# Two attention and expert layers on one core: routing the tokens inside the attention and scattering their rows to regions per expert

## The chip, the cores and the metric

One Trainium2 chip, one of its cores. The metric is the time on the device of one execution in microseconds (us), the median over runs.

## The reference

The input is x with 4 batches of 512 tokens of 128 numbers, and a context of 77 rows for each batch. Two layers follow each other. Each adds cross attention with 16 heads, and then a layer of experts, of which every token uses two of eight:

```python
x = x + tanh(g_xattn[l]) * xattn(layernorm(x), ctx)
x = x + tanh(g_ffn[l]) * ffn(layernorm(x))
# ffn: logits = x @ router; probs = softmax(logits); the two largest of 8 experts
#      h = gelu(x @ w1[e] + b1[e]);  y = h @ w2[e] + b2[e];  out = sum of prob * y
# w1[e]: 128 x 512, w2[e]: 512 x 128; all in float32
```

The second layer's attention also adds a bias from positions and a mask, and its softmax has 1 added to the denominator.

## The kernel before

Everything is written by hand for five engines (PE, DVE, ACT, POOL, SP), each with its own program in order, and semaphores between them. The 2048 tokens are 16 tiles of 128. A layer runs in three stages.

**Attention** (`attention(l)` on each engine) is a pipeline over tiles t. In PE's step t stand the scores of tile t+1 (L813), transposes of the probabilities of tile t (L841), the values and the denominator of tile t-1 (L858) and the output product of tile t-2 (L866). ACT's step has the exp (L645) and copies of the transposes (L667); DVE's has the maximum (L1115), the subtraction (L1123), the division (L1129) and the residual (L1139), which for tile t-3 comes in DVE's step t. PSUM bank 7 is passed from one user to the next (`take_bank7`). After tiles 4b+3 are added, DVE measures mean and variance (`norm_xm`), POOL refines the inverse root by twelve small instructions (L239 to L243) and writes the normalised rows (L247, `finish_xm`). In layer 0 POOL works on the keys of layer 1 and on the positions first (L494 to L505), after ACT has split them (L656, L660).

**Routing** (`routing(l)`) comes when the attention is over. PE transposes the 16 normalised tiles (L828) and makes logits (L940); DVE picks the two experts for all tiles at once and counts; PE ranks every token within its expert (L957, L961). The 4096 choices are laid out in 39 slots of 128 rows, each slot with one expert. The inverse table (which token stands in which row of which slot) comes from one-hot tables by DVE (L1253 to L1259) and POOL (L545) and 32 products (L971). The normalised rows go to DRAM by tiles of their own order (`xnd`, L410).

**Experts** (`experts(l)`): for slot s POOL gathers 128 rows by an indirect DMA (L538, ring of 8), PE transposes them (`x_turn`, L991), makes the up product (`up`, L1000) from a copy of the expert's w1 by ACT (L697), DVE adds the bias (L1309), ACT applies gelu (L688), PE makes the down product (`down`, L1010), DVE adds the second bias (`finish`, L1319), and POOL scatters the rows to `yd` (L558). PE's order is x_turn(s+3), up(s+2), down(s). Both weights and the biases of all experts lie in SBUF (4.6 MB a layer). At the end the rows are read back and combined (`combine`, L421, L1351).

## Time and profile before

| | us |
|---|---|
| median of 3 runs | 508.65 |
| lowest, highest | 507.34, 511.01 |
| the profiled execution | 510.15 |
| its span, first to last instruction | 508.3 |

| engine | busy us | share of the span | instructions |
|---|---|---|---|
| PE | 379.1 | 75% | 3796 |
| DVE | 342.6 | 67% | 857 |
| ACT | 244.0 | 48% | 441 |
| POOL | 269.4 | 53% | 347 |

The shares are averages over stages with different limits. In the trace the start lasts until 23.6 us, attention of layer 0 until 114, its routing until 147, its experts until 245, and layer 1 begins with its first scores at 265 and ends its experts at 493. A row of the timeline has the start, the duration, the engine, the line, the tiles written and read, and in brackets how long the engine was idle before it and what ended that. PEld is the weight load of PE, which overlaps its matmuls. Merged rows (x8) have one duration for the group.

### The profile page before, as it was taken

What the parts mean: (1) busy time and instruction counts of PE and PEld (TensorE: products, weight loads), DVE (VectorE), ACT (ScalarE), POOL (GpSimd) and SP (SyncE); (2) the same over time, 40 slices, a digit from 0 to 9 for tenths busy, and PEclk for the clock granted to TensorE, in tenths of its full rate; (3) what the DMA queues carried; (4) which work ended last, traced back from release to release, by engine and by line L of the source; (5) the groups of instructions that cost most, each with busy time, mean ns of one, the idle gap of its engine ahead of it and who ended that gap; (6) DMA issues with size and microseconds to landing.
All of it is one profiled execution on the core that took longest, in us unless ns stands there. A gap on an engine that the chain in (4) does not pass through costs nothing.

```text
span 508.3 us, 12239 instructions
## 1 busy us (share of the span) xinstructions
PE 379.1 (75%) x3796; PEld 316.9 (62%) x3797; DVE 342.6 (67%) x857; ACT 244.0 (48%) x441; POOL 269.4 (53%) x347
## 2 busy tenths in 40 slices
PE   5688898975249988888078999898812998889850
PEld 3266676755149977787045776676711998887740
DVE  2978999968956544444498899987678564444425
ACT  2659975640036654443244566646101565544414
POOL 3399488440267777777137404224004677777750
PEclk9969999995559999999667999989755799999985
DMA  5432202087011111111690221400100111111217
GB/s 168 88 27 54 63 8 60 5 328 171 1 36 52 46 47 48 47 47 41 186 360 7 58 55 32 104 24 3 43 0 10 48 53 51 46 45 48 51 39 229
DMA packets 44076, 35.97 MB, mean 71 GB/s; under 512 B 19275, under 2 KB 37984, under 8 KB 43488
## 3 DMA queue, kind: packets, MB, share of 16 engines
q1 hardware_dynamic: 38528, 25.31, 17.8%
q0 software_dynamic: 4992, 9.32, 6.6%
q10 hardware_dynamic: 512, 0.77, 0.5%
q8 instruction: 25, 0.41, 0.3%
q14 instruction: 19, 0.16, 0.1%
HBM read 21.91 MB, written 8.26 MB: 59 GB/s over the span
## 4 chain that ended last, share of the span: by engine, by line
PE 28%; DVE 21%; issue 18%; POOL 12%; DMA 8%; ACT 7%; SPq 4%; DVEq 1%; POOLq 0%; ACTq 0%
POOL arenaA L538 8%; PE PS L841 6%; PE PS L1000 5%; PE PS L858 5%; PE PS L1010 4%; SPq L356 3%; DVE arenaA L1259 3%; POOL yd L558 3%; DMA yd<-arenaB,sidx 2%; DMA arenaA<-xnd,gidx 2%; ACT arenaA L667 2%; ACT arenaB L645 2%; DVE arenaB L1129 2%; PE PS L866 2%; DMA arenaA<-yd 2%
## 5 line engine op out<-in xcount | busy, mean ns | idle before, releaser
L538 POOL DMA_INDIRECT arenaA<-xnd,gidx x78 | 76.0, 975 | 35.0 <-issue 20.7
L558 POOL DMA_INDIRECT yd<-arenaB,sidx x78 | 78.5, 1007 | 26.7 <-issue 22.0
L1000 PE MATMUL PS<-arenaB,arenaA 128*128 128x128 f32 x624 | 89.1, 289 | 2.4 <-DVE arenaB L1303 1.8
L688 ACT ACTIVATE arenaB<-arenaB 128x512 f32<-128x512 f32 x78 | 49.1, 630 | 85.3 <-DVE arenaB L1309 79.9
L1010 PE MATMUL PS<-W,arenaB 128*128 x624 | 86.8, 283 | 0.2
L1000 PEld LDWEIGHTS PS<-arenaB,arenaA 128*128 128x128 f32 x624 | 79.2, 199 | 5.7 <-DVE arenaB L1303 2.8
L667 ACT ACTIVATE arenaA<-PS 103x384 f32<-103x384 f32 x128 | 56.3, 488 | 45.4 <-PE PS L841 44.3
L1010 PEld LDWEIGHTS PS<-W,arenaB 128*128 128x128 f32 x624 | 75.5, 191 | 2.4 <-issue 0.8
L697 ACT ACTIVATE arenaA<-W 128x512 f32 x78 | 49.1, 630 | 41.3 <-DVE xofi L1277 34.6
L841 PE MATMUL PS<-cst,arenaB 128*103 128x128 f32 x384 | 58.8, 292 | 8.5 <-ACT arenaA L667 6.0
L1309 DVE TENSOR_TENSOR arenaB<-PS,BB 128x512 f32<-128x512 f32 x78 | 53.9, 691 | 9.1 <-PE PS L1000 9.0
L841 PEld LDWEIGHTS PS<-cst,arenaB 128*103 128x103 f32 x384 | 48.0, 178 | 16.9 <-issue 13.6
L1303 DVE COPY arenaB<-PS 128x128 f32<-128x128 f32 x78 | 22.7, 292 | 46.6 <-PE PS L1000 25.1
L1115 DVE TENSOR_REDUCE mx<-PS 128x8 f32<-128x616 f32 x64 | 48.1, 793 | 6.2 <-PE PS L813 2.9
L1319 DVE TENSOR_TENSOR arenaB<-PS,BB 128x128 f32<-128x128 f32 x78 | 22.7, 291 | 43.3 <-DMA yd<-arenaB,sidx 35.1
L1123 DVE TENSOR_TENSOR arenaB<-PS,mx 128x616 f32<-128x616 f32 x64 | 47.9, 790 | 0.1
L645 ACT ACTIVATE arenaB<-arenaB 128x616 f32<-128x616 f32 x64 | 42.5, 716 | 5.6 <-DVE arenaB L1123 5.4
L991 PE MATMUL PS<-cst,arenaA 128*128 128x128 f32 x78 | 24.6, 315 | 26.6 <-DMA arenaA<-xnd,gidx 25.3
L813 PE MATMUL PS<-kaug,qaug 96*128 96x308 f32 (+1 forms) x128 | 36.2, 387 | 10.8 <-DVE arenaB L1123 4.8
L239 POOL TENSOR_TENSOR misc<-misc 128x4 f32<-128x4 f32 (+2 forms) x27 | 5.4, 199 | 69.1 <-DVE misc L1070 67.5
L247 POOL TENSOR_SCALAR XM<-X,misc 128x128 f32<-128x128 f32 x48 | 38.1, 794 | 4.6
L1129 DVE RECIPROCAL arenaB<-PS 128x128 f32<-128x128 f32 x32 | 30.5, 953 | 4.2 <-PE PS L858 3.4
(143 smaller groups left out, 535.6 us busy)
## 6 DMA issues: line engine op xcount, KB each, us to landing
W<-in_w SPq DMA_DIRECT2D x4, 2048.0 KB, 10.5
qaug<-arenaA SPq DMA_DIRECT2D x72, 64.0 KB, 2.0
arenaA<-yd SPq DMA_DIRECT2D x16, 256.0 KB, 4.6
xnd<-XM SPq DMA_DIRECT2D x8, 256.0 KB, 3.4
arenaA<-xnd,gidx POOLq DMA_INDIRECT x78, 2.5
yd<-arenaB,sidx POOLq DMA_INDIRECT x78, 2.3
X<-in_x SPq DMA_DIRECT2D x4, 256.0 KB, 4.2
BB<-in_b SPq DMA_DIRECT2D x2, 512.0 KB, 14.2
```

The lines of the kernel that those rows point to most:

```text
L538: pool.indirect_dma_start(GX[:, s % RING, :], None, xnd[l], bass.IndirectOffsetOnAxis(ap=gidx[:, s:s + 1], axis=0))\
L558: pool.indirect_dma_start(yd[l], bass.IndirectOffsetOnAxis(ap=sidx[:, s:s + 1], axis=0), Yb[:, s % 4, :], None, bounds_check=TOPK * B * Q - 1,
L645: act.activation(Pr[:, t % 2, 2 * hf:2 * hf + 2, 0:GK], Dm[:, hf, :, :], ACT.Exp)\
L667: act.activation(PT[:, t % 2, NC3 * g:NC3 * g + NC3, :], bank(4 + m % 2)[0:CH, 0:NC3 * P].rearrange("p (c q) -> p c q", c=NC3), ACT.Copy). ...
L688: act.activation(ge[:, c % 4, :], hb[:, c % 2, :], ACT.Gelu_apprx_tanh)\
L697: act.activation(W1s[:, c % 4, :], W1[:, bass.ds(e, F)], ACT.Copy)\
L841: last = pe.transpose(bank(4 + m % 2)[0:CH, P * c:P * c + P], Pr[:, t % 2, g, CH * c:CH * c + CH], ident)
L1000: last = pe.matmul(bank(2 + c % 2)[:, P * n:P * n + P], W1s[:, c % 4, P * n:P * n + P], XT[:, c % 2, :], start=True, stop=True)
L1010: last = pe.matmul(bank(6 + c % 2)[:, 0:D], ge[:, c % 4, P * n:P * n + P], W2[:, bass.ds(at[c] + n * D, D)], start=(n == 0), stop=(n == FC ...
L1115: dve.tensor_reduce(m, s, AX.X, ALU.max).then_inc(sem("dve_chain"), 1)
L1123: dve.tensor_tensor(Dm[:, hf, :, :].rearrange("p g (j k) -> p g j k", j=JH), s, m.unsqueeze(3).to_broadcast([P, 2, JH, KV]), ALU.subtract)\
L1309: dve.tensor_tensor(hb[:, c % 2, :].rearrange("p (n q) -> p n q", n=FC), bank(2 + c % 2).rearrange("p (n q) -> p n q", n=FC), BB[:, bass.d ...
```

## The change

The separate routing stage goes. The tiles are now routed in six groups (units) of 4, 4, 2, 2, 2 and 2 tiles while the attention runs. For a unit u with step r = first tile + tiles + 2, the raw rows are transposed in PE's step r (`raw_turn`), the logits come in step r+1, the experts are chosen in DVE's step r+2 (`choose`, by the max and max_index instructions), PE ranks them in its step r+2 (`place`), and DVE makes the row numbers in its step r+3 (`rank`). The logits use a router whose mean is taken out, so they need no normalised rows. POOL still refines the inverse root, and ACT now writes the normalised rows, once for each of the two choices, with the token's number behind them (`apply`, in ACT's step r+1 for the first three units). POOL scatters these rows, 8 or 4 indirect DMAs a unit and 32 a layer, into a DRAM table `xd` that has a region for each expert (`scatter_rows`, `dispatch`). The table (9 MB) is cleared by seven DMAs that ACT issues in layer 0 (`clear_rows`).

In the experts, SP loads each slot's rows (128 x 129) from the region by an ordinary DMA, and each slot's w1 with both biases (128 x 644, 322 KB) into a ring of six (`slot_loads`); the weights' load waits until slot s-6 has finished. The gathers and ACT's w1 copies are gone, w1 and the biases no longer lie in SBUF, and only w2 is loaded ahead. DVE gets two small instructions a slot that make the row numbers for the scatter (`row_ids`). The mask of layer 1 is prepared in the experts of layer 0, after slot 4.

```diff
+SW = F + FC + D
+WRING = 6
 SLOTS = B * Q * TOPK // P + E - 1
+ROW = D + 1
+REGION = B * Q
+UNITS = ((0, 4), (4, 4), (8, 2), (10, 2), (12, 2), (14, 2))
+NU = len(UNITS)
...
+        def route_step(u):
+
+            return UNITS[u][0] + UNITS[u][1] + 2
...
+            def slot_loads(l):
+
+                sp.wait_ge(sem("soff_ready"), l + 1)
+                for s in range(SLOTS):
+                    e = sp.value_load(soff[0:1, 1, s:s + 1], min_val=0, max_val=(E - 1) * SW)
+                    if s >= WRING:
+                        sp.wait_ge(sem(f"y_ready{l}"), s - WRING + 1)
+                    sp.dma_start(WS[:, s % WRING, :], w1b[l][:, bass.ds(e, SW)]).then_inc(sem(f"ws_in{s % WRING}"), 16)
+                    if s == 0:
+                        sp.wait_ge(sem(f"xd_in{l}"), 16 * PAIRS)
+                    r = sp.value_load(soff[0:1, 2, s:s + 1], min_val=0, max_val=E * REGION + (E - 1) * P)
+                    if s >= RING:
+                        sp.wait_ge(sem(f"xT_ps{l}"), s - RING + 1)
+                        sp.wait_ge(sem(f"sid_ready{l}"), s - RING + 1)
+                    sp.dma_start(XS[:, s % RING, :], xd[bass.ds(r, P), :]).then_inc(sem(f"xs_in{s % RING}"), 16)
...
+            def finish_xm(l, u):
+
+                guesses[0] += 1
+                pool.wait_ge(sem("guess_ready"), guesses[0])
+                t0, n = UNITS[u]
+                newton(pool, link, t0, n)
+                link(pool.tensor_tensor(rstd[:, 2, t0:t0 + n], mv[:, t0:t0 + n, 0], rstd[:, 0, t0:t0 + n], ALU.mult))
+                pool.tensor_scalar(rstd[:, 2, t0:t0 + n], rstd[:, 2, t0:t0 + n], -1.0, None, ALU.mult)\
+                    .then_inc(sem(f"scale_ready{l}"), 1)
+                apart(f"scale_ready{l}", u + 1)
+
+            def scatter_rows(l, u):
+
+                if l == 0 and u == 0:
+                    pool.wait_ge(sem("xd_clear"), 16 * ZPARTS)
+                pool.wait_ge(sem("dest_ready"), NU * l + u + 1)
+                pool.wait_ge(sem("xr_ready"), NU * l + u + 1)
+                t0, n = UNITS[u]
+                for t in range(t0, t0 + n):
+                    for k in range(TOPK):
+                        pool.indirect_dma_start(xd, bass.IndirectOffsetOnAxis(ap=dest[:, t, k:k + 1], axis=0),
+                                                XR[:, t, k, :], None).then_inc(sem(f"xd_in{l}"), 16)
+
+            def dispatch(l):
+
+                for u in range(NU):
+                    if u < NU - 2:
+                        finish_xm(l, u)
+                    if u == NU - 3:
+                        finish_xm(l, u + 1)
+                    scatter_rows(l, u)
...
-                def gather(s):
-                    pool.indirect_dma_start(GX[:, s % RING, :], None, xnd[l],
-                                            bass.IndirectOffsetOnAxis(ap=gidx[:, s:s + 1], axis=0))\
-                        .then_inc(sem(f"gath{s % RING}"), 16)
-
-
-                pool.wait_ge(sem(f"ohhi_ready{l}"), 1)
-                for half in range(2):
-                    pool.tensor_tensor(*tk_product(half)).then_inc(sem(f"ohtk{l}"), 1)
-                    apart(f"ohtk{l}", half + 1)
-                pool.wait_ge(sem(f"gidx_ready{l}"), 1)
-                pool.wait_ge(sem(f"xnd_in{l}"), 16 * B)
-                pool.wait_ge(sem(f"resid{l}"), NT)
-                for s in range(RING):
-                    gather(s)
-                pool.wait_ge(sem(f"sidx_ready{l}"), 1)
+                    pool.wait_ge(sem("xd_in0"), 16 * PAIRS)
+                    finish_norm(TPB, TPB, "xn_pool")
+                    apart("xn_pool", B)
+                    finish_norm(2 * TPB, NT - 2 * TPB, "xn_pool")
+                    apart("xn_pool", 2 * (B - 1))
+
+                dispatch(l)
+
                 for s in range(SLOTS):
-                    if s + RING < SLOTS:
-                        pool.wait_ge(sem(f"xT_ps{l}"), s + 1)
-                        gather(s + RING)
+                    pool.wait_ge(sem(f"sid_ready{l}"), s + 1)
...
+            def apply(l, u):
+
+                t0, n = UNITS[u]
+                if u == NU - 1:
+                    act.wait_ge(sem("scale_own"), l + 1)
+                else:
+                    act.wait_ge(sem(f"scale_ready{l}"), u + 1)
+                if u == 0:
+                    act.wait_ge(sem("ids_ready"), 1)
+                for t in range(t0, t0 + n):
+                    last = act.activation(XR[:, t, :, 0:D], X[:, t, :].unsqueeze(1).to_broadcast([P, TOPK, D]),
+                                          ACT.Identity, bias=rstd[:, 2, t:t + 1], scale=rstd[:, 0, t:t + 1])
+                last.then_inc(sem("xr_ready"), 1)
...
+                    if l == 0 and ZPART * t < ZROWS:
+                        clear_rows(t)
+                    if l == 0 and t == 1:
+
+                        act.wait_ge(sem("rwc_ps"), 1)
+                        act.activation(rwc[:, :, :].rearrange("p l e -> p (l e)"), bank(7)[:, 0:LAYERS * E], ACT.Copy)\
+                           .then_inc(sem("rwc_ready"), 1)
+                    for u in range(NU - 2):
+                        if t == route_step(u):
+                            raw_copy(l, u)
+                        if t == route_step(u) + 1 and u < NU - 3:
+                            apply(l, u)
...
+            def raw_turn(l, u):
+
+                t0, n = UNITS[u]
+                pe.wait_ge(sem(f"resid{l}"), t0 + n)
+                if route_step(u) < NT:
+                    take_bank7(l)
+                    reader[l] = ("raw_ready", NU * l + u + 1)
...
+                if route_step(u) + 2 < NT:
+                    take_bank7(l)
+                    reader[l] = ("rank_done", NU * l + u + 1)
...
+                    for u in range(NU):
+                        if t == route_step(u) + 2:
+                            place(l, u)
+                        if t == route_step(u) + 1:
+                            logits(l, u)
+                        if t == route_step(u):
+                            raw_turn(l, u)
...
+            def choose(l, u):
+
+                t0, n = UNITS[u]
+                dve.wait_ge(sem("lg_ps"), NU * l + u + 1)
+                dve.tensor_copy(L[:, t0:t0 + n, :], logit_bank(u)[:, 0:E * n].rearrange("p (i e) -> p i e", e=E))\
+                   .then_inc(sem("lg_read"), 1)
+                dve.wait_ge(sem("lg_read"), NU * l + u + 1)
+                for t in range(t0, t0 + n):
+                    last = dve.max(top[:, t, :], L[:, t, :])
+                link(last)
+                for t in range(t0, t0 + n):
+                    last = dve.max_index(pick[:, t, :], top[:, t, :], L[:, t, :])
...
+            def rank(l, u):
+
+                t0, n = UNITS[u]
+                dve.wait_ge(sem("place_ps"), NU * l + u + 1)
+                held = where[:, 0:n * TOPK * E].rearrange("p (i k e) -> p i k e", i=n, k=TOPK)
+                at = place_bank(u)[:, 0:E * n].rearrange("p (i e) -> p i e", e=E)
+                dve.tensor_tensor(held, at.unsqueeze(2).to_broadcast([P, n, TOPK, E]), chosen[:, t0:t0 + n, :, :],
+                                  ALU.mult).then_inc(sem("rank_done"), 1)
+                dve.wait_ge(sem("rank_done"), NU * l + u + 1)
+                with nc.allow_low_precision(reason="row numbers, whole and below 2**15"):
+                    dve.tensor_reduce(dest[:, t0:t0 + n, :], held, AX.X, ALU.add).then_inc(sem("dest_ready"), 1)
...
+                    for u in range(NU):
+                        if t == route_step(u) + 3:
+                            rank(l, u)
+                        if t == route_step(u) + 2:
+                            choose(l, u)
+                        if t == route_step(u):
+                            norm_xm(l, u)
...
+                divide(l, NT - 2)
+                choose(l, NU - 3)
+                divide(l, NT - 1)
+                residual(l, NT - 2)
+                norm_xm(l, NU - 2)
+                rank(l, NU - 3)
+                residual(l, NT - 1)
+                choose(l, NU - 2)
+                norm_xm(l, NU - 1)
+                rank(l, NU - 2)
+                choose(l, NU - 1)
+                rank(l, NU - 1)
...
+                dve.tensor_copy(soff[:, 2, :], offs[0:1, 1, :]).then_inc(sem("soff_ready"), 1)
...
+                def row_ids(s):
+                    dve.wait_ge(sem(f"xs_in{s % RING}"), rows_in(l, s))
+                    link(dve.copy_predicated(rowid[:, s:s + 1], valid[:, s:s + 1], XS[:, s % RING, D:ROW]))
+                    dve.tensor_copy(sidx[:, s:s + 1], rowid[:, s:s + 1]).then_inc(sem(f"sid_ready{l}"), 1)
```

On ACT, in layer 0 at the end of step 6 and in steps 7 and 8, there stood before (L594 the copy of the transposed x, L645 exp, L667 copies, L610 a copy of the queries):

```order
L594 ACTIVATE xnT<-PS 128x512 [waits xt_ps0]
L645 ACTIVATE arenaB<-arenaB 128x2x308 [waits pt_ps0,sub0] x2
L667 ACTIVATE arenaA<-PS 103x384 [waits pt_ps0,o_ps0]
L667 ACTIVATE arenaA<-PS 103x384 [waits pt_ps0] x3
L645 ACTIVATE arenaB<-arenaB 128x2x308 [waits pt_ps0,sub0] x2
L610 ACTIVATE arenaA<-PS 128x512 [waits qa_in0,q_ps0]
L667 ACTIVATE arenaA<-PS 103x384 [waits pt_ps0,o_ps0]
```

and now (L718, L696 and L615 are those copies, exp and the x copy; L655 clears, L648 is `raw_copy`, L668 `apply` of unit 0):

```order
L615 ACTIVATE xnT<-PS 128x512 [waits xt_ps0]
L655 DMA xd<-maskw 128x4x516
L648 ACTIVATE arenaA<-PS 128x512 [waits raw_ps]
L696 ACTIVATE arenaB<-arenaB 128x2x308 [waits pt_ps0,sub0] x2
L718 ACTIVATE arenaA<-PS 103x384 [waits pt_ps0,o_ps0]
L718 ACTIVATE arenaA<-PS 103x384 [waits pt_ps0] x3
L668 ACTIVATE XR<-X,misc 128x2x128 [waits ids_ready,scale_ready0]
L668 ACTIVATE XR<-X,misc 128x2x128 x3
L696 ACTIVATE arenaB<-arenaB 128x2x308 [waits pt_ps0,sub0] x2
L631 ACTIVATE arenaA<-PS 128x512 [waits qa_in0,q_ps0]
```

The rows of unit 0 stand ahead of the exp of tile 8 (the second L696) and wait for `scale_ready0`, which POOL signals.

On POOL, in layer 0 after the last normalised rows of the attention, there stood before (L545 the one-hot product, L538 gather, L558 scatter):

```order
L247 TENSOR_SCALAR XM<-X,misc 128x128 [waits pool_chain] x4
L545 TENSOR_TENSOR arenaA<-arenaA,cst 128x16x39 [waits ohhi_ready0,xm_ready0]
L545 TENSOR_TENSOR arenaA<-arenaA,cst 128x16x39 [waits ohtk0]
L538 DMA arenaA<-xnd,gidx 128x128 [waits xnd_in0,resid0,gidx_ready0,ohtk0]
L538 DMA arenaA<-xnd,gidx 128x128 x7
L538 DMA arenaA<-xnd,gidx 128x128 [waits xT_ps0,sidx_ready0]
L558 DMA yd<-arenaB,sidx 4096x128 [waits y_ready0]
```

and now, at the end of `finish_xm` of unit 1 and the start of that of unit 2 (L508 is the scatter to `xd`):

```order
L256 TENSOR_TENSOR misc<-misc 128x4 [waits pool_chain]
L494 TENSOR_TENSOR misc<-misc 128x4 [waits pool_chain]
L495 TENSOR_SCALAR misc<-misc 128x4 [waits pool_chain]
L508 DMA xd<-XR,dest 17408x129 [waits xr_ready,dest_ready,scale_ready0]
L508 DMA xd<-XR,dest 17408x129 x7
L252 TENSOR_TENSOR misc<-misc 128x2 [waits guess_ready]
L253 TENSOR_TENSOR misc<-misc 128x2 [waits pool_chain]
```

The eight scatters of unit 1 stand between the two, and the signal for `scale_ready0` of unit 2 comes after them.

On PE, in layer 0 at the end of step 12, there stood before (L841 transposes, L813 scores of the next tile):

```order
L841 MATMUL PS<-cst,arenaB 103x128 [waits pt_ready0,exp0]
L841 MATMUL PS<-cst,arenaB 103x128 x2
L841 MATMUL PS<-cst,arenaB 103x128 [waits pt_ready0]
L841 MATMUL PS<-cst,arenaB 103x128 x2
L813 MATMUL PS<-kaug,qaug 128x308 [waits sub0]
L813 MATMUL PS<-kaug,qaug 128x308
```

and now (L874 transposes; L943 to L949 `place` of unit 1, L913 `raw_turn` of unit 2, L856 the scores of tile 14):

```order
L874 MATMUL PS<-cst,arenaB 103x128 [waits pt_ready0]
L874 MATMUL PS<-cst,arenaB 103x128 x2
L943 MATMUL PS<-chosen,trib 128x32 [waits resid0,before_ready,chosen]
L943 MATMUL PS<-chosen,trib 128x32
L945 MATMUL PS<-before,onesb 128x40
L949 MATMUL PS<-chosen,onesb 128x32 x2
L949 MATMUL PS<-chosen,onesb 128x24 x2
L949 MATMUL PS<-chosen,onesb 128x16 x2
L949 MATMUL PS<-chosen,onesb 128x8 x2
L913 MATMUL PS<-cst,X 128x128 [waits rank_done,resid0]
L913 MATMUL PS<-cst,X 128x128
L856 MATMUL PS<-kaug,qaug 128x308 [waits sub0]
```

Between the transposes of tile 12 and the scores of tile 14 there are now two waits, for the residual of tile 9 and for DVE's `rank` of unit 1.

## Rows read from the trace of the kernel before

**Rows 1.** Busy time by stretch: layer 0's routing, layer 0's experts.
```profile
core 0: us, PE busy (x) PEld busy (x) DVE busy (x) ACT busy (x) POOL busy (x), PEclk, DMA share, GB/s
118.00:147.00 29.00, 7.60 (x63) 5.75 (x62) 24.32 (x62) 3.87 (x6) 7.70 (x6) 0.50 0.21 53
147.00:243.00 96.00, 85.33 (x661) 79.24 (x661) 46.77 (x116) 47.23 (x76) 72.18 (x73) 0.98 0.17 47
```

**Rows 2.** Timeline in layer 0's experts, late: start us, duration us, engine, line.
```profile
229.51 1.01 POOL L558 DMA_INDIRECT yd<-arenaB,sidx  x1 [0.30 <-issue]
...
230.83 0.97 POOL L538 DMA_INDIRECT arenaA<-xnd,gidx  x1 [0.30 <-issue]
...
231.20 0.14 PEld L991 LDWEIGHTS PS<-cst,arenaA 128*128 128x128 f32 x1 [0.88 <-DMA arenaA<-xnd,gidx]
```

**Rows 3.** Timeline, the same experts early: PE's transpose, DVE.
```profile
152.71 0.14 PEld L991 LDWEIGHTS PS<-cst,arenaA 128*128 128x128 f32 x1
...
154.61 0.14 PEld L991 LDWEIGHTS PS<-cst,arenaA 128*128 128x128 f32 x1
...
153.87 0.29 DVE L1303 COPY arenaB<-PS 128x128 f32<-128x128 f32 x1 [0.43 <-issue]
```

**Rows 4.** Timeline, the last slot's result and the first read after it.
```profile
241.48 0.29 DVE L1319 TENSOR_TENSOR arenaB<-PS,BB 128x128 f32<-128x128 f32 x1 [0.93 <-PE PS L1010]
...
245.28 2.02 SPq L421 DMA_DIRECT2D arenaA<-yd  x4
```

**Rows 5.** Timeline, layer 0 from the last residual to the first up product.
```profile
113.80 0.35 DVE L1139 SCALAR_TENSOR_TENSOR X<-PS,tg,X 128x128 f32<-128x128 f32 x1 [0.58 <-PE PS L866]
...
147.62 1.70 PE L1000 MATMUL PS<-arenaB,arenaA 128*128 128x128 f32 x7
```

**Rows 6.** Timeline of POOL in layer 0: positions, then the first norm.
```profile
64.77 4.54 POOL L501 TENSOR_TENSOR W<-W 32x2048 f32<-32x2048 f32 x1 [8.37 <-ACT W L660]
...
77.09 4.54 POOL L505 TENSOR_TENSOR pos<-W 32x2048 fp32r<-32x2048 f32 x1
...
81.70 0.20 POOL L239 TENSOR_TENSOR misc<-misc 128x4 f32<-128x4 f32 x1
...
85.20 0.80 POOL L247 TENSOR_SCALAR XM<-X,misc 128x128 f32<-128x128 f32 x1
```

**Rows 7.** Timeline, layer 0: exp of tiles 8 and 14, scores of tile 13.
```profile
71.12 1.32 ACT L645 ACTIVATE arenaB<-arenaB 128x616 f32<-128x616 f32 x2
...
90.04 0.81 PE L813 MATMUL PS<-kaug,qaug 96*128 96x308 f32 x4
...
99.30 1.32 ACT L645 ACTIVATE arenaB<-arenaB 128x616 f32<-128x616 f32 x2
```

**Rows 8.** Timeline, layer 1: scores of tiles 6, 7, 13; exp 14; first up.
```profile
297.79 0.39 PE L813 MATMUL PS<-kaug,qaug 128*128 128x308 f32 x1
...
302.45 0.38 PE L813 MATMUL PS<-kaug,qaug 128*128 128x308 f32 x1
...
304.03 0.38 DVE L1060 BATCH_NORM_AGGREGATE misc<-misc 128x2 f32<-128x6 f32 x4
...
336.26 0.39 PE L813 MATMUL PS<-kaug,qaug 128*128 128x308 f32 x1
...
346.27 1.32 ACT L645 ACTIVATE arenaB<-arenaB 128x616 f32<-128x616 f32 x2
...
395.52 0.85 PE L1000 MATMUL PS<-arenaB,arenaA 128*128 128x128 f32 x3
```

**Rows 9.** DMA issues: tiles, queue, count, KB each, median us to landing.
```profile
qaug<-arenaA SPq DMA_DIRECT2D x72, 64.0 KB, 2.0
arenaA<-yd SPq DMA_DIRECT2D x16, 256.0 KB, 4.6
xnd<-XM SPq DMA_DIRECT2D x8, 256.0 KB, 3.4
```

**Rows 10.** Timeline of SP's queue: 32 small issues in a row.
```profile
82.47 20.09 SPq L393 DMA_DIRECT2D kaug<-scratch  x32
```

624 lines of the change are left out of this document (278 added, 346 removed).

## Prediction

> **What bounds the kernel now.** I read the busy time by stretch first, then the timeline of each stage for the engine that is late in it, and the list of DMA issues last, for what a load or a scatter takes until it has landed. The experts show PE busy 85.3 of 96 us, yet POOL sets their later part: a scatter and a gather stand on it for each slot, 1.01 and 0.97 us with 0.30 of issue ahead of each, which is 2.58 us a slot, and PE's transpose waits 0.88 us for a gather [rows 1, 2]. Early in the stage, while gathers lie ready in the ring, PE turns a new slot every 154.61 - 152.71 = 1.90 us without a wait [rows 3]. From the first up product at 147.62 to the last result at 241.48 are 39 slots and the two by which `up` runs ahead: 93.86 / 41 = 2.29 us on average [rows 4, 5]. The routing is the other stage that the change goes for. From the last residual at 113.80 to the first up product at 147.62 pass 33.8 us, in which DVE is busy most and PE hardly, at a granted clock of 0.50 (1.2 GHz, against 0.98 in the experts) [rows 1, 5]. Attention steps take about 4.6 us, as 302.45 - 297.79 in layer 1 [rows 8].
>
> **The new order makes a ring of waits.** ACT's `apply` of unit u stands in the middle of its attention program and waits for `scale_ready`, which POOL gives from `finish_xm`. POOL does this only after the scatters of unit u-1, and those wait for `dest`, which DVE makes from a step of the attention that itself needs ACT. Queued behind ACT's wait is the exp of the next tile, for which PE and DVE wait with everything else.
>
> **Layer 0, first wait.** POOL's work on positions still comes first. It starts at 64.77 and its last product, of 4.54 us, starts at 77.09 and ends at 81.63; the first norm's twelve small instructions run from 81.70 to 85.20, 0.29 each [rows 6]. With two more, unit 0's scale is ready at 85.8. `apply` writes four tiles; ACT takes 0.66 for 616 elements [rows 7], so I take 0.40 for 256 and 1.6 in all (bounds 0.8 and 2.6). ACT also issues seven clearing DMAs of 0.63 each, by SP's 32 issues in 20.09 us [rows 10], and has the raw copy: I carry 2.0 us of it (bounds 0 and 4). The exp of tile 8 then starts at 89.4 where it was 71.12 [rows 7]: **+18.3 us**. Nothing covers this, since all work of the later tiles stands behind it.
>
> **Layer 0, second wait.** `place` of unit 0 costs 1.0 on the way, the logits of unit 1 0.9, and `apply` of unit 1 1.5 (estimates from 0.1 us for a small instruction, 4 in 0.38 [rows 8], and its waits). The scores of tile 13 go from 90.04 [rows 7] to 90.04 + 18.3 + 3.4 = 111.7. `dest` of unit 1 stands in DVE's step 13: `choose` of ten small instructions with its waits 1.35, the norm 1.45, a step of 4.6, rank 0.8, so 8.1 after, at 119.8. Its eight scatters cost (1.01 + 0.97) / 2 + 0.30 = 1.29 each [rows 2], 10.4, and `finish_xm` of unit 2 has 14 small instructions, 4.2: `scale_ready` comes at T2 = 134.4. The exp of tile 14, which stands behind that wait, starts at 135.2 instead of 99.30 [rows 7]; ACT idles about 9 us ahead of it. PE's own new wait, for `rank` of unit 1, ends at 119.8 and lies under this one.
>
> **Layer 0, the tail.** From T2: `dest` of unit 2 a step and 0.5 later, +5.1; four scatters, +10.3; `finish_xm` of unit 3, +14.4; the guess for unit 4 from DVE, +16.4, and its finish, +20.6; twelve scatters of 1.29, +36.1; a landing, +37.5 = 171.9. The slot table on DVE is ready near T2 + 29 and hidden. SP then reads two registers a slot (0.2 each, an estimate between nothing and the 0.63 of an issue) and issues two DMAs of 0.6 each. 64 KB land in 2.0 us on that queue [rows 9], and PE turns three slots before its first up product, so 3.2 + 2 x 1.9 = 7.0. First up product at 178.9 against 147.62 [rows 5]: **+31.3 us**.
>
> **Layer 1** has no positions work, so the first wait hardly binds. Ahead of the scores of tile 13 stand the raw turn with its bank wait 1.35, logits 0.9, `apply` 0.7, choose and place 2.2, logits 0.9: +6.0 on 336.26 [rows 8] (bounds 3 and 9). Then as before: `dest` of unit 1 at 350.4, + 10.4 + 4.2 = 364.9 for T2, where the exp of tile 14 was at 346.27, + 37.5 + 7.0 = 409.4 against 395.52 [rows 8]: **+13.9 us**, and 1.0 for products at the low clock after the long idle.
>
> **Experts.** POOL has 1.29 us a slot left and drops out, so PE's 1.90 is late next, unless SP is. SP's program is in order: the load of rows for slot s stands behind the weights' load of s, which waits until slot s-6 is finished, and PE turns slot s in step s-3. Between lie two periods: 2p = 0.75 (the result and its signals) + 0.6 issue + 0.4 registers + landing. With the 2.0 of a 64 KB load p is 1.9, with 2.6 behind 322 KB of weights it is 2.2; with the 3.4 of a 256 KB transfer [rows 9] 2.6. DVE gets two small instructions, 0.3 us with their wait, where it is busy 46.8 of 96 us and stands idle 0.43 ahead of a copy [rows 1, 3]: hidden, and up to 0.3 a slot (12 us a layer) if they stand in the chain. I take p = 2.1, between the two lower ends: 39 x (2.29 - 2.10) = 7.4 gained. The last scatter goes without a backlog; from the last result to the first read pass 3.8 us now [rows 4], of which I take off 1.1. So **-8.5 us a layer**, with the ends -16.3 at 1.90 and +11 at 2.6. The masks, three instructions of 1232 elements at 1.3 each by ACT's rate [rows 7], stand on DVE after slot 4 of layer 0: **+2.5** (bounds 0 and 4).
>
> **Sum.** 510.15 for the profiled execution + 31.3 + 13.9 + 1.0 - 17.0 + 2.5 = 541.9. The median of the runs lies 1.5 under the profiled execution (508.65), and I forecast 541.
>
> **A rule against the change.** The new scatters run while DVE is at its densest. In the experts a scatter takes 1.01 us and a gather 0.97, with DVE busy half the time [rows 1, 2]; nothing there is stretched. If DVE held POOL's work on a scatter for the 0.75 us of a 616-wide instruction, 20 scatters of each chain would cost 15 us a layer, 30 in all, and the time would be 571. The Trainium skill, "SBUF — State Buffer", section "Who interferes with whom", states such a mechanism: the port that VectorE shares with GpSimd is an exclusive lock, and a DMA that looks stalled by VectorE is one whose descriptors GpSimd makes. By that rule the forecast is too low; the rows above bear it out for none of the scatters beside DVE's present work.
>
> **Rivals.**
> *The waits are hidden and it is faster.* If POOL had the scales ready in time (its scatters much shorter than 1.29, positions done earlier), only DVE's added work would stand in the attention, 7.3 us a layer. After the last residual: one finish 4.2, twelve scatters 15.5, landing 1.4 and the first loads 7.0, less 1.0 of overlap, are 27.1, against 33.8 less 0.3 [rows 5]: -6.4. Experts at 1.90 give -16.3. 510.15 + 2 x (7.3 - 6.4 - 16.3) + 2.5 = 482. For it: the experts' gain is real. Against: order and rows 6 put the first scale at 85.8 whatever the scatters cost.
> *The waits are shorter.* If the 0.30 of issue is no part of the pace of scatters in a row, 24 of them in a chain save 7.2 a layer; with experts at 1.95 another 5.9: 541 - 26 = 515. Between it and the forecast I price it at 518.
> *SP bounds the experts.* Slower than before, and slower than forecast: the order of waits on one queue puts the landing of rows on the path. It decides from a landing over 2.1 us, where p passes 1.90. At 3.4 the two layers lose 11 each instead of gaining 8.5: 580. The rows are a quarter of such a transfer, so I price it at 566.
> *The routing is not off the path at all.* The change says that it routes during the attention; if the scatters of the last units end the stage as above, it does so only for the first. This is part of the forecast.
>
> **How the numbers follow.** The forecast's case (525 to 556) 0.50; shorter waits 0.16; SP-bound experts (556 to 582) 0.15; the held port 0.05; hidden waits 0.14. The range 512 to 572 leaves out the hidden case and the upper end of two others, a little under 2 in 10. A difference of 1% (5 us) is about what a measurement of this kernel can tell from none. Faster by more: 0.12 of the hidden case. Within 1%: its other 0.02 and 0.05 of the shorter waits. Slower: the remaining 0.81.
>
> **What would show it.** In the changed profile, layer 0: ACT idle for about 15 us ahead of `apply` of unit 0, ended by POOL; the exp of tile 8 near 89. In both layers ACT idle for about 9 us ahead of `apply` of unit 2, released by a POOL chain that follows eight scatters at 1.29 us. The first up products near 179 and, from the first scores of layer 1, as far behind them as +14. In the experts PE's transposes wait for SP's rows with a period near 2.1. It is wrong if ACT never waits for POOL there, if the scatters' pace is below 1 us or above 1.6, or if the period is 1.9 or over 2.3; and wrong as a whole under 514.

## The result and the profile after

The changed kernel takes 569.41 us in the median of 4 runs (562.97 to 577.76), against 509.74 for the kernel before in 4 runs (507.34 to 511.01): a ratio of 1.114 with a 95% interval of 1.110 to 1.119. It is 11% slower. The ratio, like all ratios below, leaves out runs over 1.5% above the fastest of their kernel, here the one of 577.76. The forecast was 541, slower, with a range to 572. The profiled execution has a span of 569.2 us against 508.3, 60.9 more.

The engines' line of the page, and of its 40 slices the bytes moved:

```profile
PE 377.7 (66%) x3800; PEld 315.7 (55%) x3800; DVE 353.6 (62%) x1135; ACT 213.5 (38%) x399; POOL 238.1 (42%) x371
...
GB/s 194 46 196 148 245 167 1 90 21 210 20 24 91 179 161 192 198 203 195 59 294 3 58 10 67 40 75 25 14 20 57 105 161 192 187 180 183 193 42 222
```

PE and ACT have no more to do than before; DVE has 11 us more and POOL 31 less. So the 61 us are time in which engines wait. The last row shows where the new loads run: in the experts the traffic is 161 to 203 GB/s, where it was about 40 to 53.

The first up product and the last result, of layer 0 and then of layer 1, from the timeline of PE and DVE (rows 4, 5 and 8 are their counterparts):

```profile
187.67 2.56 PE L1062 MATMUL PS<-arenaB,arenaA 128*128 128x128 f32 x11
...
281.66 0.29 DVE L1388 TENSOR_TENSOR arenaB<-PS,arenaA 128x128 f32<-128x128 f32 x1 [0.64 <-PE PS L1072]
...
454.68 1.70 PE L1062 MATMUL PS<-arenaB,arenaA 128*128 128x128 f32 x7
...
550.85 0.29 DVE L1388 TENSOR_TENSOR arenaB<-PS,arenaA 128x128 f32<-128x128 f32 x1 [0.64 <-PE PS L1072]
```

| stage | before | after | difference | forecast |
|---|---|---|---|---|
| start to first up product, layer 0 | 147.62 | 187.67 | +40.1 | +31.3 |
| experts of layer 0 | 93.86 | 93.99 | +0.1 | -7.4 for the slots, +2.5 for the masks |
| combining, attention and routing to the first up product, layer 1 | 154.04 | 173.02 | +19.0 | +13.8 (13.9 and 1.0, less 1.1 behind the last result) |
| experts of layer 1 | 94.29 | 96.17 | +1.9 | -7.4 |
| last result to the end | 18.5 | 18.4 | -0.1 | -1.1 |

(The last result of layer 1 stood at 489.81 before.) The two stages that lose lost more than forecast. The experts were to give back 14.8 us in their slots, and the masks to take 2.5 of it; together they came out 2.0 longer.

**The attention.** ACT's timeline, layer 0 and the last row layer 1: L668 is `apply`, L696 exp (they answer to [rows 7, 8]):

```profile
94.06 2.08 ACT L668 ACTIVATE XR<-X,misc 128x256 f32<-128x256 f32 x4 [12.08 <-POOL misc L495]
96.04 1.31 ACT L696 ACTIVATE arenaB<-arenaB 128x616 f32<-128x616 f32 x2
...
118.38 2.08 ACT L668 ACTIVATE XR<-X,misc 128x256 f32<-128x256 f32 x4
...
140.81 1.09 ACT L668 ACTIVATE XR<-X,misc 128x256 f32<-128x256 f32 x2 [6.83 <-POOL misc L495]
141.81 1.30 ACT L696 ACTIVATE arenaB<-arenaB 128x616 f32<-128x616 f32 x2
...
404.88 1.09 ACT L668 ACTIVATE XR<-X,misc 128x256 f32<-128x256 f32 x2 [9.12 <-POOL misc L495]
```

The first `apply` waits 12.08 us for POOL (L495, the last step of a scale), and the exp of tile 8 stands right behind it at 96.04, where it was 71.12. `apply` of unit 1 waits for nothing; its four rows take 2.08 us. That of unit 2 waits 6.83 us in layer 0 and 9.12 in layer 1, and the exp of tile 14 starts at 141.81 instead of 99.30. POOL's side of it (L554 to L558 the positions, L495 a scale, L508 scatters; [rows 6]):

```profile
73.19 4.51 POOL L554 TENSOR_TENSOR scratch<-scratch,W 32x2048 f32<-32x2048 f32 x1 [17.43 <-ACT W L711]
...
93.80 0.23 POOL L495 TENSOR_SCALAR misc<-misc 128x4 f32<-128x4 f32 x1
...
126.93 1.06 POOL L508 DMA_INDIRECT xd<-XR,dest  x1 [8.58 <-DVE dest L1236]
128.30 0.96 POOL L508 DMA_INDIRECT xd<-XR,dest  x1 [0.30 <-issue]
...
135.88 0.96 POOL L508 DMA_INDIRECT xd<-XR,dest  x1 [0.30 <-issue]
...
140.54 0.23 POOL L495 TENSOR_SCALAR misc<-misc 128x2 f32<-128x2 f32 x1
...
177.59 0.95 POOL L508 DMA_INDIRECT xd<-XR,dest  x1 [0.30 <-issue]
```

The positions start at 73.19, the scale of unit 0 comes at 94.03, 20.8 us later. Eight scatters, 1.26 us apart, run from 126.93 to 136.84, and only then is the scale of unit 2 worked out, which ends at 140.77. The last of the 32 scatters is issued at 177.59, and 10.1 us later PE makes its first up product.

A wait that was not forecast stands earlier, ahead of the scores of tile 4 in layer 0, and the windows over it show why (columns as in [rows 1]):

```profile
51.29 1.39 PE L856 MATMUL PS<-kaug,qaug 96*128 96x308 f32 x4 [7.19 <-DMA qaug<-arenaA]
```

```profile
43.00:46.00 3.00, 1.10 (x10) 0.86 (x9) 0.44 (x2) 2.63 (x6) 2.91 (x2) 1.00 0.80 251
46.00:49.00 3.00, 0.00 (x0) 0.00 (x0) 0.00 (x0) 1.57 (x5) 2.91 (x2) 0.68 1.06 358
```

The DMA engines are 80% busy and then full, at 251 and 358 GB/s, while the clears of `xd` are under way, and PE waits 7.19 us for the queries of batch 1 (`qaug`), 64 KB each, that stand among them.

**The experts.** One piece of the chain of work that ended last (start, duration, what), from a weights' issue on SP (L401) over a register's load (L404), the landing of the rows, the transpose (L1053), the up product (L1062), the bias (L1373) and a result (L1388) to the next weights' issue:

```profile
247.05 0.34 SPq L401
...
247.44 0.27 SPq L404
...
248.20 2.91 DMA arenaA<-xd
...
251.15 0.33 PE PS L1053
251.49 0.91 PE PS L1062 x8
...
252.42 0.69 DVE arenaB L1373
...
253.35 0.30 DVE arenaB L1388
...
253.81 0.33 SPq L401
```

The rows take 2.91 us to land, and the way round takes 253.81 - 247.05 = 6.76 us. In that time three slots go by, 2.25 us for each. Between such pieces the chain runs along SP itself, whose issues of weights (L401) and rows (L408) follow each other with a register's load between:

```profile
240.06 0.33 SPq L401 DMA_DIRECT2D arenaA<-in_w1b  x1
241.18 0.33 SPq L408 DMA_DIRECT2D arenaA<-xd  x1
242.25 0.33 SPq L401 DMA_DIRECT2D arenaA<-in_w1b  x1
```

That is 2.19 us a slot without any wait: 0.33 for an issue and about 0.75 from its end to the next, for the register. (The load instruction itself has 0.27 us in the profile; arithmetic on the register and a bounds check follow it.) The issues of the page give what a load takes ([rows 9] had 2.0 for 64 KB):

```profile
arenaA<-in_w1b SPq DMA_DIRECT2D x78, 322.0 KB, 3.2
...
arenaA<-xd SPq DMA_DIRECT2D x78, 64.5 KB, 2.7
```

Two bounds of nearly one size, 2.19 by SP's program and 2.25 by the chain through the rows, thus stand over PE's 1.90. A third thing happens once: in layer 0, the masks are some 3.4 us of work in a row on DVE after slot 4, and between two results stand 4.76 us. In every version with the change that gap is 4.75 or 4.76.

### The profile page after: what moved, and what is told of

Read it like the earlier page. It is cut to its first block, busy times and chain, and to the rows that moved or that the text cites. A ratio compares the mean times of both kernels' runs of the same rounds, so it can differ in the third digit from the quotient of the medians.

```text
span 569.2 us, 12375 instructions
## 1 busy us (share of the span) xinstructions
PE 377.7 (66%) x3800; PEld 315.7 (55%) x3800; DVE 353.6 (62%) x1135; ACT 213.5 (38%) x399; POOL 238.1 (42%) x371
## 4 chain that ended last, share of the span: by engine, by line
PE 21%; SPq 17%; DVE 17%; DMA 14%; issue 13%; POOL 12%; ACT 5%; POOLq 0%; ACTq 0%; DVEq 0%
DMA arenaA<-xd 9%; POOL xd L508 6%; PE PS L874 5%; PE PS L891 4%; SPq L404 4%; PE PS L1062 4%; SPq L401 3%; SPq L371 3%; SPq L398 3%; SPq L408 3%; DVE arenaB L1180 2%; DVE arenaB L1174 2%; DVE arenaB L1373 2%; DVE mx L1166 2%; DMA qaug<-arenaA 1%
## 5 line engine op out<-in xcount | busy, mean ns | idle before, releaser
L508 POOL DMA_INDIRECT xd<-XR,dest x64 | 62.7, 980 | 77.3 <-DVE dest L1236 48.9
L874 PE MATMUL PS<-cst,arenaB 128*103 128x128 f32 x384 | 65.2, 313 | 36.0 <-ACT arenaB L696 30.7
L1062 PE MATMUL PS<-arenaB,arenaA 128*128 128x128 f32 x624 | 86.3, 284 | 1.1 <-DVE arenaB L1366 1.1
L1373 DVE TENSOR_TENSOR arenaB<-PS,arenaA 128x512 f32<-128x512 f32 x78 | 53.9, 691 | 49.1 <-PE PS L1062 49.0
L1072 PE MATMUL PS<-W,arenaB 128*128 x624 | 83.3, 277 | 0.2
L718 ACT ACTIVATE arenaA<-PS 103x384 f32<-103x384 f32 x128 | 57.2, 488 | 61.1 <-PE PS L874 56.1
L1062 PEld LDWEIGHTS PS<-arenaB,arenaA 128*128 128x128 f32 x624 | 79.4, 200 | 1.4 <-DVE arenaB L1366 1.4
L874 PEld LDWEIGHTS PS<-cst,arenaB 128*103 128x103 f32 x384 | 52.9, 194 | 46.5 <-ACT arenaB L696 32.7
L1053 PE MATMUL PS<-cst,arenaA 128*128 128x128 f32 x78 | 25.2, 323 | 66.5 <-DMA arenaA<-xd 66.2
L1053 PEld LDWEIGHTS PS<-cst,arenaA 128*128 128x128 f32 x78 | 11.3, 145 | 75.9 <-DMA arenaA<-xd 42.7
L856 PE MATMUL PS<-kaug,qaug 96*128 96x308 f32 (+1 forms) x128 | 37.2, 396 | 18.1 <-DMA qaug<-arenaA 10.1
L696 ACT ACTIVATE arenaB<-arenaB 128x616 f32<-128x616 f32 x64 | 42.4, 711 | 5.5 <-DVE arenaB L1174 5.4
L1180 DVE RECIPROCAL arenaB<-PS 128x128 f32<-128x128 f32 x32 | 30.5, 952 | 13.3 <-PE PS L891 12.9
L856 PEld LDWEIGHTS PS<-kaug,qaug 96*128 96x128 f32 (+1 forms) x128 | 24.2, 212 | 22.0 <-DMA qaug<-arenaA 10.8
L252 POOL TENSOR_TENSOR misc<-misc 128x2 f32<-128x2 f32 (+3 forms) x39 | 7.7, 198 | 59.4 <-DVE misc L1121 57.2
L891 PE MATMUL PS<-arenaA,vbd 103*32 103x128 f32 x768 | 30.2, 295 | 2.6 <-DVE arenaB L1184 2.5
## 6 DMA issues: line engine op xcount, KB each, us to landing
arenaA<-xd SPq DMA_DIRECT2D x78, 64.5 KB, 2.7
```

The lines of the kernel that those rows point to most:

```text
L508: pool.indirect_dma_start(xd, bass.IndirectOffsetOnAxis(ap=dest[:, t, k:k + 1], axis=0), XR[:, t, k, :], None).then_inc(sem(f"xd_in{l}"), 16)
L718: act.activation(PT[:, t % 2, NC3 * g:NC3 * g + NC3, :], bank(4 + m % 2)[0:CH, 0:NC3 * P].rearrange("p (c q) -> p c q", c=NC3), ACT.Copy). ...
L856: last = pe.matmul(bank(g)[:, 0:GK], qaug[0:K, b % 2, g, at:at + P], rhs, start=True, stop=(l == 0))
L874: last = pe.transpose(bank(4 + m % 2)[0:CH, P * c:P * c + P], Pr[:, t % 2, g, CH * c:CH * c + CH], ident)
L891: last = pe.matmul(bank(6)[32 * g:32 * g + 32, P * den:P * den + P], lhs, PT[:, t % 2, NC3 * g + c, :], start=(c == 0), stop=(c == NC3 - 1))
L1062: last = pe.matmul(bank(2 + s % 2)[:, P * n:P * n + P], WS[:, s % WRING, P * n:P * n + P], XT[:, s % 2, :], start=True, stop=True)
```

## The experiments

Ratios are to the kernel before, timed on the same chip beside each, with their 95% intervals; the changed kernel's is 1.114. A difference in ratio of 0.01 is about 5 us. Every experiment starts from the changed kernel.

**POOL's order, first wait.** In layer 0 the positions move behind the first `finish_xm`:

```diff
-            pool.wait_ge(sem("pos_parts"), 2)
...
                     if u < NU - 2:
                         finish_xm(l, u)
+                    if l == 0 and u == 0:
+                        query_positions()
```

> POOL works out unit 0's scale in layer 0 before the positions instead of after them; nothing else changes. Theory (a ring of waits through POOL): the exp of tile 8 starts near 82.5 us instead of 96.0, since its 12 us wait goes, but the positions and the eight scatters of unit 0 now stand ahead of unit 1's scale, so `apply` of unit 1 waits about 7 us for POOL where it waited for nothing, and only 5 to 7 us are left of the 13: about 563. Rival (the wait is only moved slack, the added work of DVE and PE sets the pace): no change, 569. Second rival (the first wait was the only one that counts): 13 us less, 556.

Measured: 561.54 us, ratio 1.102 (1.097 to 1.107), so 6 to 8 us faster. POOL and ACT in it (L558 the first step of the positions, L508 scatters, L673 `apply`, L701 exp):

```profile
74.17 4.51 POOL L558 TENSOR_TENSOR scratch<-scratch,W 32x2048 f32<-32x2048 f32 x1
...
91.95 1.22 POOL L508 DMA_INDIRECT xd<-XR,dest  x1 [0.96 <-POOL pos L562]
...
83.06 2.06 ACT L673 ACTIVATE XR<-X,misc 128x256 f32<-128x256 f32 x4
85.03 1.31 ACT L701 ACTIVATE arenaB<-arenaB 128x616 f32<-128x616 f32 x2
...
129.77 1.09 ACT L673 ACTIVATE XR<-X,misc 128x256 f32<-128x256 f32 x2 [6.65 <-POOL misc L495]
```

The exp of tile 8 starts at 85.03, 11 us earlier, without a wait. The guess for unit 0 came before ACT's last part of the positions, so these start only 1 us later than before and hold up nothing: the 7 us expected for unit 1 did not come. Unit 2's wait is as it was (6.65), and the exp of tile 14 stays 11 us early; of that, 7.3 are left at the first up product (180.4). The tail took 3.7 us longer here because TensorE's granted clock was lower in it; the rows on this stand below, behind e3_both.

**POOL's order, second wait.** The scale of unit u+1 is worked out ahead of the scatters of unit u:

```diff
-                for u in range(NU):
+                finish_xm(l, 0)
+                scatter_rows(l, 0)
+                finish_xm(l, 1)
+                for u in range(1, NU):
                     if u < NU - 2:
-                        finish_xm(l, u)
-                    if u == NU - 3:
-                        finish_xm(l, u + 1)
+                        finish_xm(l, u + 1)
                     scatter_rows(l, u)
```

> POOL works out the scale of unit u+1 before it scatters unit u, from unit 1 on, in both layers. Theory: ACT's idle time ahead of `apply` of unit 2 (6.8 us in layer 0, 9.1 us in layer 1) goes, and the first up products come 6 and 9 us earlier: about 554 (551 to 558). Rival (the attention is late by POOL's total work or by DVE's added work, so the order on POOL does not matter): 566 to 570.

Measured: 558.29 us, ratio 1.093 (1.088 to 1.098), 11 us faster. ACT no longer waits for POOL ahead of unit 2 in either layer. The first up product comes 4.5 us earlier in layer 0 (183.17), and layer 1's stage is 6.9 us shorter (166.15). The wait itself went in full: from the exp of tile 13 to that of tile 14 pass 7.9 us instead of 14.8 in layer 0, and 7.0 instead of 15.0 in layer 1. In layer 0 the exp of tile 14 comes 7.0 us earlier, and 2.5 of them are lost in the tail, again at a lower clock. Layer 1's 6.9 alone would show nothing, as that stage varies by more than this between versions with the same attention (below).

**Both**, with unit 1's scale also ahead of unit 0's scatters:

> Both reorderings of POOL: in layer 0 unit 0's scale ahead of the positions and unit 1's ahead of unit 0's scatters, and from there, in both layers, the scale of unit u+1 ahead of the scatters of unit u. Theory (ACT's three waits for POOL are one ring, so the two edits add up and a little more, since POOL is no longer late for unit 2 after the positions): none of ACT's waits for a scale in the attention is over 2 us, the first up product of layer 0 comes near 170 instead of 187.7 and layer 1's attention is 7 us shorter: 545 (541 to 550). Rival (the edits share one reserve, as POOL's total work in layer 0 is the bound after the first): no better than the better of the two alone, 556 to 559.

Measured: 542.94 us, ratio 1.067 (1.063 to 1.072). The two gains of 6 to 8 and 11 us become 24 to 26, more than their sum. Part of this is seen: from the exp of tile 8 to that of tile 14 pass 45.8 us in the changed kernel and in e1_norm_first, 38.9 in e2_scale_ahead and 34.7 here. How much the third reordering adds, no run separates; in e1_norm_first ACT did not wait for unit 1's scale. The first up product of layer 0 comes at 168.76. Its rows (the first up product; then layer 1, `place` of unit 1 and `raw_turn` of unit 2) show waits of PE that are left:

```profile
168.76 1.49 PE L1068 MATMUL PS<-arenaB,arenaA 128*128 128x128 f32 x6
...
371.46 0.20 PE L949 MATMUL PS<-chosen,trib 128*128 128x32 bf16 x2 [1.51 <-DVE X L1197]
...
372.79 0.66 PE L919 MATMUL PS<-cst,X 128*128 128x128 f32 x2 [0.90 <-DVE misc L1238]
```

PE waits 1.51 us for a residual (L1197) and 0.90 for `rank` (L1238) in the middle of a step, with the next scores behind them: the two waits that the order of PE's program put there. No run took them out.

**The granted clock.** The profiled executions also differ where no edit touches them, and in two places the clock explains it. The same stretches of time in the same parts of the program, first layer 0's tail in the changed kernel and in e6_small_w (an edit in the experts alone), then layer 1 around tile 4 in the changed kernel and in e5_fixed_w (columns as in [rows 1], the clock is the third figure from the end):

```profile
148.00:157.00 9.00, 6.69 (x125) 5.34 (x125) 3.50 (x13) 3.21 (x8) 6.78 (x18) 1.00 0.10 32
148.00:157.00 9.00, 7.50 (x78) 5.88 (x82) 2.14 (x10) 2.96 (x6) 6.69 (x18) 0.59 0.10 32
325.00:336.00 11.00, 8.77 (x78) 6.58 (x79) 4.95 (x9) 3.98 (x9) 0.00 (x0) 0.69 0.08 19
325.00:336.00 11.00, 9.65 (x137) 7.05 (x138) 8.16 (x13) 6.12 (x13) 0.00 (x0) 1.00 0.05 11
```

From the exp of tile 15 to `apply` of unit 3 pass 9.1 us at a granted clock of 1.00 (2.4 GHz; the changed kernel, e5_fixed_w) and 13.3 to 13.7 at 0.50 to 0.57 (near 1.2 GHz; e1_norm_first, e4_clear_early, e6_small_w, e7_rows_act, e9_rows_lead, c3_and_apply). In layer 1 the step from the exp of tile 3 to that of tile 4 takes 6.3 to 6.9 us at 1.00, 8.0 to 8.4 at 0.79 or 0.80, and 10.1 at 0.66, in the changed kernel alone. Ahead of these scores PE waits for a load of queries, 2.25 us in the changed kernel and 1.49 in e5_fixed_w. So single stages of two versions can differ by several us for no edit: the stage from the experts of layer 0 to the first up product of layer 1 takes 164.9 to 173.0 us over the seven versions with the same attention in layer 1 (the changed kernel and six of the runs). Why the clock in layer 0's tail stays low in one run and not in another, the traces don't show.

**The clears.** First, all seven issued before the attention:

```diff
                     k_high(0)
+                    for i in range(ZPARTS):
+                        clear_rows(i)
                 xnT_copy(l, 0)
...
-                    if l == 0 and ZPART * t < ZROWS:
-                        clear_rows(t)
```

> All seven clearing DMAs (9 MB) are issued by ACT at about 11 us, before the attention, instead of one in each of its steps 0 to 6. Theory (the clears hold up the queries' DMAs ahead of the scores of tile 4, where PE idles 7.2 us): that wait goes or shrinks to 1 us, and as nothing behind it waits for another time, 6 to 8 us are gained: about 562. Rival (POOL's positions would be late anyway): 569. Against it: loads of the first 35 us could be held up instead, at most 6 us.

Measured: 579.97 us, ratio 1.135 (1.130 to 1.140), 10 us slower. Both theories missed what happened, which one row of ACT's queue and one of PE show:

```profile
9.60 2.39 ACTq L655 DMA_DIRECT2D xd<-maskw  x3
...
30.00 2.85 PE L822 MATMUL PS<-xnT,wq 128*96 128x512 f32 x3 [15.93 <-ACT xnT L615]
```

The first three issues took 2.39 us, all seven 19.61, up to 4.65 for one. ACT, which has to issue them, did nothing else meanwhile, and PE waited 15.93 us for its first copy of x. The wait ahead of tile 4 was indeed gone (10.5 us from the exp of tile 3 to that of tile 5, against 19.6), but the start was paid for it: the exp of tile 0 comes 16.6 us later. Second, the clears later:

```diff
+CLEAR_AT = (0, 4, 5, 6, 7, 8, 9)
...
-                    if l == 0 and ZPART * t < ZROWS:
-                        clear_rows(t)
+                    if l == 0 and t in CLEAR_AT:
+                        clear_rows(CLEAR_AT.index(t))
```

> The clearing DMAs are issued in ACT's steps 0, 4, 5, 6, 7, 8 and 9 instead of 0 to 6, so that none is under way while the queries of batch 1 are loaded ahead of the scores of tile 4. Theory (the clears' 350 to 400 GB/s hold up those small loads): PE's 7.2 us of waiting ahead of tile 4's scores goes, positions start 7 us earlier as well, and 6 to 7 us are gained: 562 (560 to 565). Rival (the loads are late for another reason, or the clears hold up the next batches' loads as much): 567 to 570.

Measured: 572.67 us, ratio 1.125 (1.120 to 1.130), not faster. Its rows on ACT (exp of tile 4, the last clear's issue, `apply` of unit 1) and POOL (the first scatter):

```profile
48.81 1.32 ACT L697 ACTIVATE arenaB<-arenaB 128x616 f32<-128x616 f32 x2
...
100.09 0.38 ACTq L656 DMA_DIRECT2D xd<-maskw  x1
...
107.14 1.22 POOL L509 DMA_INDIRECT xd<-XR,dest  x1 [23.23 <-DMA xd<-maskw]
...
121.21 2.07 ACT L669 ACTIVATE XR<-X,misc 128x256 f32<-128x256 f32 x4 [10.64 <-POOL misc L496]
```

The exp of tile 4 starts at 48.81 instead of 58.93, so the clears were the cause of that wait. But the last clear is now issued at 100.09, the first scatter waits for it until 107.14, POOL works out unit 1's scale after it, and `apply` of unit 1 waits 10.64 us. The gain went into the ring of waits once more.

**SP's program or the transfers.** One register load fewer:

```diff
-                    e = sp.value_load(soff[0:1, 1, s:s + 1], min_val=0, max_val=(E - 1) * SW)
...
-                    sp.dma_start(WS[:, s % WRING, :], w1b[l][:, bass.ds(e, SW)])
+                    sp.dma_start(WS[:, s % WRING, :], w1b[l][:, 0:SW])
```

> SP loads the weights of each slot from a constant address, expert 0 for all slots, so the w1 and biases of the other experts are left out; the bytes, waits and issues are the same, one register load a slot (0.74 us on SP) is gone. Theory (SP's program is the pace: two register loads and two issues take 2.15 us a slot): the period falls from 2.29 to the 1.90 to 2.0 of PE, 11 to 15 us a layer, about 543 (539 to 549). Rival (the transfers or their landing set the pace, 388 KB a slot at about 190 GB/s): the period stays at 2.25 to 2.3, about 568.

Measured: 563.91 us, but from 556.79 to 576.33, too far apart to tell by time. The stages tell it: 94.5 us from the first up product to the last result in layer 0 and 90.9 in layer 1, by 41 slots 2.30 and 2.22, where the changed kernel has 2.29 and 2.35. The theory, that SP's program alone is the pace, fell: SP had a register load a slot less to do, and the period went nowhere near 1.90. What is left is the chain shown above, which goes through the landing of the rows and does not hold the load that was taken out. (The profiled execution is 13 us shorter than the changed kernel's, but 8 of them lie between the experts of layer 0 and those of layer 1, which the edit leaves alone.)

Fewer bytes with the same instructions:

> From slot 6 on, SP loads 128 instead of 644 numbers a partition of each slot's weights (64 KB instead of 322); the rest of w1 and the biases stays that of an earlier slot, so most of the up products use wrong weights. Registers, waits and issues are the same. Theory (the rows' landing of 2.7 to 4 us is stretched by the weights' bytes ahead of them on the queue, and that stretches the chain over three slots): rows land in 2.0 to 2.4, the chain falls under SP's own 2.15 us a slot, the period from 2.29 to 2.15 to 2.2: about 560 (557 to 564). Rival (the landing does not depend on the weights' bytes): 2.29, 568. Second rival (bytes alone are the bound): 1.9, 540.

```diff
-                    sp.dma_start(WS[:, s % WRING, :], w1b[l][:, bass.ds(e, SW)])
+                    if s < WRING:
+                        sp.dma_start(WS[:, s % WRING, :], w1b[l][:, bass.ds(e, SW)])
+                    else:
+                        sp.dma_start(WS[:, s % WRING, 0:P], w1b[l][:, bass.ds(e, P)])
```

Measured: 561.67 us, ratio 1.098 (1.091 to 1.105); the experts' periods are 2.21 and 2.20. Its DMA issues:

```profile
arenaA<-xd SPq DMA_DIRECT2D x78, 64.5 KB, 1.8
arenaA<-in_w1b SPq DMA_DIRECT2D x66, 64.0 KB, 1.9
```

The rows land in 1.8 us instead of 2.7, so the weights' bytes do stretch their landing; the chain is shorter by 0.9, 0.3 a slot, and SP's 2.19 is left as the bound, as the periods say. The bytes are not the bound by themselves.

All bytes again, and the rows of slot s+2 issued ahead of the weights of slot s (`LEAD` is 3; the part of the edit that matters):

> SP still issues all loads, but the rows of slot s+2 are issued before SP waits to load the weights of slot s. Theory (the chain over three slots is the bound, and SP's own program with 2.15 us a slot is right behind it): the period falls only to 2.15, 5 us a layer shorter than 2.29, about 559 (556 to 562). If SP's program is hidden altogether: 1.95, 543. Rival (the rate of transfers): 568.

```diff
+                    if s >= 1 and s - 1 + LEAD < SLOTS:
+                        load_rows(s - 1 + LEAD)
                     e = sp.value_load(soff[0:1, 1, s:s + 1], min_val=0, max_val=(E - 1) * SW)
                     if s >= WRING:
                         sp.wait_ge(sem(f"y_ready{l}"), s - WRING + 1)
```

Measured: 559.63 us, ratio 1.103 (1.097 to 1.109), periods 2.25 and 2.21: the chain cut in another way, and again SP's program is left. Between 206 and 239 us its issues of weights follow each other at 2.19 to 2.20 us nearly all the time. Last, both bounds cut: ACT loads the rows, five slots ahead (`AHEAD`), and SP's loop is left with the weights alone:

```diff
                     act.activation(ge[:, s % 4, :], hb[:, s % 2, :], ACT.Gelu_apprx_tanh)\
                        .then_inc(sem(f"gelu{l}"), 1)
+                    if s + AHEAD < SLOTS:
+                        load_rows(l, s + AHEAD)
```

> The rows of the slots are loaded by ACT, five slots ahead of its gelu, instead of by SP behind the weights' load that waits for the result of slot s-6. The same registers are read, the same bytes move. Theory (the chain result, weights' issue, register, rows' landing of 2.9 to 4.2 us, transpose, up product, bias, result closes over three slots and sets the period): the chain is cut, PE's 1.90 is the bound, the period 1.90 to 2.0 and the experts 12 to 15 us a layer shorter: 542 (538 to 548). Rival (the DMA engines' rate is the bound at 190 GB/s): the period stays 2.25 to 2.3, 568. Second rival (ACT's own work, 0.63 gelu, 0.75 register, 0.35 issue, is late for gelu): period 2.1 to 2.2, 557.

Measured: 534.73 us, ratio 1.052 (1.048 to 1.055), 32 to 35 us faster, more than expected. PE's transposes and ACT's issue, then the loads:

```profile
226.12 0.27 PE L1062 MATMUL PS<-cst,arenaA 128*128 128x128 f32 x1
...
228.02 0.27 PE L1062 MATMUL PS<-cst,arenaA 128*128 128x128 f32 x1
...
226.90 0.36 ACTq L751 DMA_DIRECT2D arenaA<-xd  x1
```

```profile
arenaA<-in_w1b SPq DMA_DIRECT2D x78, 322.0 KB, 4.0
...
arenaA<-xd ACTq DMA_DIRECT2D x78, 64.5 KB, 4.1
```

The transposes follow at 1.90 us. The loads take longer than ever, 4.0 and 4.1 us, at 203 to 214 GB/s against 178 in the changed kernel, and PE hardly waits: the rate of the transfers was not the bound. The distance at which the rows were issued and SP's own program were. This one run takes both away; e6_small_w and e9_rows_lead are the ones that leave SP's program alone. The periods over the layers are 1.96 and 1.86. Layer 0 takes 4.1 us more than layer 1 here, and with nothing else in the way that is what the masks cost: the results follow at 1.90 nearly throughout, with 4.76 and 2.94 us around them.

**Put together.**

> The two edits of POOL's order (e3_both) and the rows loaded by ACT (e7_rows_act) together. Theory (two separate causes, the ring of waits in the attention and the chain of loads in the experts): the gains of 26.5 and 34.7 us add up from 569.4 to 508 (504 to 513), level with the kernel before. Rival (they share something, as ACT's time or the DMA queues): 515 or more.

Measured: 512.14 us, ratio 1.005 (1.001 to 1.008). From 1.114, e3_both took 0.047 and e7_rows_act 0.063; together 0.109. The two causes add up: they share nothing that these times show.

> As c1_act_pool, with the clears in ACT's steps 0, 4, 5, 6, 6, 7 and 8: none beside the queries' loads of batch 1, and the last of them before unit 0's rows are scattered (in e10_clear_later it landed 13 us after that was due). Theory: the 7 to 10 us ahead of tile 4's scores are gained and not given back: 8 us less than c1_act_pool, about 500 (497 to 504). Rival (they are lost again at the scatters of unit 0, or at the queries of batches 2 and 3): within 2 us of c1_act_pool.

Measured: 504.48 us, ratio 0.990 (0.987 to 0.993): the clears, issued where neither the queries nor the first scatter wait for them, are worth 7.5 us, and this version is 1% faster than the kernel before.

> As c2_and_clear, with `apply` of units 0 to 2 behind ACT's next exp instead of ahead of it. Theory (apply's 2.1, 2.1 and 1.1 us stand on the path of each step in which they are): 3 to 5 us a layer, about 493 (489 to 497). Rival (ACT has slack there, or the copies that follow are as urgent as the exp): no change from c2_and_clear.

```diff
+                    for u in range(NU - 3):
+                        if t == route_step(u) + 2:
+                            apply(l, u)
...
-                        if t == route_step(u) + 1 and u < NU - 3:
-                            apply(l, u)
```

Measured: 504.66 us, ratio 0.990 (0.987 to 0.994): no change from the last. The rival held: either ACT has slack there, or the copies behind `apply` are as urgent as the exp. This run does not tell which.

In c2_and_clear the first up products stand at 161.78 and 406.17, the last results at 244.97 and 481.76. Against the kernel before, the stages up to the first up product are still 14.2 and 7.2 us longer, and the experts 10.7 and 18.7 us shorter. So everything up to the first up product, with the routing inside the attention and the clears, took longer in each version that was tried, and what the change can win lies in the experts, where the gathers left POOL.

## Why the forecast was right, and where it was off

**How near it was.** The measured 569 lies outside the forecast's own case (525 to 556) and in the part of the range that was there for experts bound by SP. The kernel lost 60 us, nearly twice the 32 of the sum. By stages the sum was short by 14.3 us in the experts, 8.8 ahead of layer 0's, 5.2 ahead of layer 1's, and 1.0 behind the last result, all on one side. That the time still fell inside the range is partly luck; the direction is not.

**Direction and mechanism.** The ring of waits (ACT's `apply` for POOL's scale, POOL's scale behind scatters that wait for a later step) is the larger part of what was forecast, and it is there at both places named; e1_norm_first, e2_scale_ahead and e3_both take it apart, for 24 to 26 of the 60 us. The other 32 to 35 are the experts' two bounds (e7_rows_act), and there the forecast had a gain. `apply` of unit 1 takes 2.08 us, where 1.5 with its waits stood in the forecast, and does not wait.

**First wait, layer 0.** The forecast had the exp of tile 8 at 89.4, the trace has 96.0. The step that was mis-sized is the carry of 2.0 us for ACT's clears: it counted their issue on ACT and not what their 9 MB do to other loads. That was the 7.2 us ahead of tile 4, 10 in the exp (e10_clear_later). POOL's work on the positions then took 16.8 us as before and the scale 4.0.

**Second wait.** T2 was put at 134.4 and came at 140.8, 6.4 later, carried over from the first. The idle time of ACT was 6.8 (forecast about 9), in layer 1 9.1. The scatters came at 1.26 us (forecast 1.29), and the tail from T2 to the first up product took 46.9 us against 44.5: the guess for unit 4 came 18.2 us after T2 and not 16.4, and the rest is the landing of the last scatters and small waits.

**Layer 1.** It was +19.0 for +13.9. The scores of tile 13 came 6.05 us later than before, counted from the last result of layer 0, for a forecast of +6.0; but 4.0 of them are the step of tile 4 (10.1 us at a granted clock of 0.66, for 6.1 before; 6.4 at full clock in e5_fixed_w), which was no term, and the rest is 2.0. Two errors met there, and that the sum fits is luck. T2 then came at +18.4 for +18.6. The whole miss is in the tail, 49.8 us for 44.5: the guess for unit 4 came 21.1 us after T2, 2.9 later than in layer 0, and from `apply` of unit 2 to that of unit 3 the granted clock was 0.63, for 0.84 in layer 0. For the low clock the forecast had 1.0.

**Experts.** This is the step that failed. A gain of 14.8 us in the slots and 2.2 behind them was forecast, with a period near 2.1; the periods came out 2.29 and 2.35, in layer 1 over the 2.3 that the prediction itself names as a sign of being wrong. The chain from a result over SP and the rows was the right one in kind. Its stretch from a result to the turn of the rows, for which the prediction adds up two periods, took 0.46 + 1.15 + 2.95 = 4.56 us in the piece shown, so 2.28 a period, against 3.75 for a quiet queue and 4.35 behind the weights (2.1 was taken as the period). What was too small is the landing: 2.91 here and 2.7 in the median, for 2.0 to 2.6. Issue and register together are 1.15 for 1.0, since 0.33 instead of 0.6 for the issue nearly makes up for 0.8 instead of 0.4 for the registers. The same two sizes did harm elsewhere: SP's own program was not among the bounds, and two issues and two registers a slot are 1.6 us by the forecast's sizes, under PE's 1.90, but 2.19 in the trace. The third rival, SP as the bound of the experts, had the right engine with a chance of 0.15, though a period of 2.3 and not 2.6.

The Trainium skill, "DMA: Bandwidth & Descriptors", section "Latency and other measured facts", gives some 600 ns as the least for a `tensor_load`. The trace does not agree for the instruction itself, which took 0.26 to 0.30 us in all 78 cases, and the measurement decides; it is the 0.75 us with what follows it that counts in SP's program. The same section has HBM's latency grow with its load; 1.8, 2.7 and 4.1 us for the same 64.5 KB in e6_small_w, in the changed kernel and in e7_rows_act agree in direction, but no run tells that latency from the queueing behind the weights.

**Masks.** They stood for +2.5, with 4 as the upper bound. In e7_rows_act, where nothing else is in the way, they cost 4.1; in the changed kernel part of that may lie under the other bounds.

**DVE and POOL.** The rule on the shared port would have stretched the scatters beside dense work of DVE. From 104 to 114 us, with DVE in its attention work, the scatters took 0.95 to 0.96 us, no more than in [rows 2] (only the first of each group took 1.06 to 1.22). By the Trainium skill, "SBUF — State Buffer", section "Who interferes with whom", this was to be expected; the prediction applied the rule too widely: by that section a `tensor_reduce` never contends on this chip, nor does an instruction of VectorE with at most one input in SBUF, outside its two-port modes, and DVE's 616-wide instructions are of these two kinds. The trace agrees for the scatters. What looks like the lock shows once, the other way round: in e10_clear_later DVE's comparison of two SBUF inputs (`chosen`, L1222) started at 75.96 and took 3.98 us, for 0.23 at 112.13, and ended with POOL's `tensor_tensor` of the positions (75.36 to 79.86).

## What to carry to other kernels

When work is moved into a pipeline, follow each new wait to what its releaser does first: an engine in order that both serves a stage and waits for its later steps closes a ring, and its remedy is the order of two calls. For a load whose address depends on a result, count the landing under the load of its neighbours, the register, and the issue engine's own time per slot, then ask how many slots the chain spans. Cut every bound at once when they are close: each cut alone took 5 to 10 us off the experts' 190 here, both took 34. And before a few us of one stage are put down to an edit, look at the granted clock of that stage in both traces.

## What the runs showed of the hardware that was not expected

- Seven DMA issues on ACT's queue, six of 1.3 MB and one of 1.0, took 19.61 us in a row (0.42 to 4.65 each), against 0.38 to 0.43 us each when one was issued per step. ACT's other work stood still meanwhile.
- A register load from SBUF ahead of a DMA with a computed address, with the arithmetic and the check that follow it, costs about 0.75 us on the issuing engine, 0.27 of it for the load.
- While large transfers on ACT's queue kept the DMA engines at 251 and 358 GB/s, PE waited 7.19 us for 64 KB loads of SP's queue.
- The same stretch of PE's work took 9.1 us at a granted clock of 1.00 and 13.3 to 13.7 at 0.50 to 0.57, in executions whose program was the same there.
- One instruction of DVE with two inputs in SBUF took 3.98 us instead of 0.23 beside a `tensor_tensor` of POOL (e10_clear_later).
- The choice of two experts by `max` and `max_index` is cheap: in e10_clear_later four tiles took 0.37 us for the first and 0.65 for the second (111.05 to 112.10).
